# Expert tiles of one size, against full tiles and pairs of half tiles

## The edit

The 39 tiles of 256 rows become 25 full tiles and 11 pairs: a pair is a tile of two halves of 128 rows, each with an expert of its own. The order is 5 full tiles, 11 pairs, 20 full tiles. A pair's rows come by two DMAs, its first layer is 96 products of 128 columns, and its gelus, affine steps and biases are done by halves. Its two adds are ordered one after the other, as both halves may hold the same token. Behind the last pair the sum so far is copied to the output, and the 20 full tiles left add straight into the output. The table is planned in three parts for two.

```diff
+FULL_TILES, PAIRS = 25, 11
+PAIR_END = EARLY_TILES + PAIRS
-    NT = (2 * T) // TILE + E - 1
+    NT = FULL_TILES + PAIRS
+    SLOTS = FULL_TILES + 2 * PAIRS
...
+        def half_slot(j, s):
+            return j * 2 + (FULL_TILES - 2 * EARLY_TILES + s)
+        def experts_of(eng, j, pair):
+            return [load_expert(eng, half_slot(j, s)) for s in range(2)] if pair else [load_expert(eng, slot_of(j))]
...
+            def load_halves(j, par):
+                for s in range(2):
+                    n = half_slot(j, s)
+                    at = sp.value_load(tile_row[0:1, bass.ds(n, 1)], min_val=0, max_val=E * REGION)
+                    sp.dma_start(rows_r[par][:, s, :], rows_dram[bass.ds(at, P), :]).then_inc(rows_in[par], 16)
...
-            over_tiles(sp, more_rows)
+            over_pairs(sp, lambda j, par: more_rows(j, par, True))
+            sp.wait_ge(tables, 4)
+            for j in range(PAIR_END - 2, PAIR_END + 2):
+                more_rows(j, j % 2)
+            sp.wait_ge(y_added, 32 * PAIR_END)
+            sp.dma_start(out_v, acc_dram[0:T, :]).then_inc(out_stored, 16)
+            over_late(sp, more_rows, PAIR_END + 2)
             sp.wait_ge(x2_stored, 16 * B)
             sp.wait_ge(y_added, 16 * 2 * NT)
-            sp.dma_start(out_v, acc_dram[0:T, :]).then_inc(out_stored, 16)
             sp.wait_ge(out_stored, 16)
...
                 for s in range(2):
-                    pool.indirect_dma_start(acc_dram[:, :], bass.IndirectOffsetOnAxis(ap=y_idx[par][:, s:s + 1], axis=0),
+                    if pair and s == 1:
+                        pool.wait_ge(y_added, 32 * j + 16)
+                        settle(pool)
+                    pool.indirect_dma_start(to, bass.IndirectOffsetOnAxis(ap=y_idx[par][:, s:s + 1], axis=0),
                                             y_out[par][:, s, :], None, compute_op=ALU.add).then_inc(y_added, 16)
...
+            pool.wait_ge(out_stored, 16)
+            with pool.Fori(0, (NT - PAIR_END) // 2) as i:
+                add_rows(i * 2 + PAIR_END, 0, out_v)
+                add_rows(i * 2 + PAIR_END + 1, 1, out_v)
...
# gelus, on ScalarE
+                        for s, e in enumerate(experts):
+                            cols = slice(i * TILE + s * wide, i * TILE + (s + 1) * wide)
+                            last = act.activation(hid[:, m, cols], bank_h[m][:, cols], ACT.Gelu,
+                                                  bias=b1_s[:, bass.ds(e * HC + 2 * m + i, 1)], scale=1.0 / W_SCALE)
...
# first layer, on TensorE
+                        for s, e in enumerate(experts):
+                            rows = slice(s * wide, (s + 1) * wide)
+                            pairs = []
+                            for c in range(DC):
+                                at = e * (DC * H) + c * H + (2 * m + i) * P
+                                pairs += three(w1_hi[:, bass.ds(at, P)], w1_lo[:, bass.ds(at, P)], z_hi[:, c, rows], z_lo[:, c, rows])
+                            last = products(bank_h[m][:, i * TILE + s * wide:i * TILE + (s + 1) * wide], pairs)
...
# rows_split, on VectorE
+                    for s, e in enumerate(experts):
+                        col = bass.ds(e * DC + c, 1)
+                        last = v.tensor_scalar(z_aff[:, c, s * wide:(s + 1) * wide], bank[:, c * TILE + s * wide:c * TILE + (s + 1) * wide],
+                                               els_s[:, col], elb_s[:, col], ALU.mult, ALU.add)
...
-            plan_others()
+            plan_halves()       # 18 linked steps, and plan() of the 22 half tiles
...
+            tile(3, 1, (False, True))
+            plan_late()         # 1 linked step, and plan() of the 20 full tiles
+            tile(4, 0, (False, True))
+            over_pairs(v, lambda j, par: tile(j, par, (True, True)))
```

More of the change, by code:

```diff
@@ L44, in build @@
     HC = H // P
-    NT = (2 * T) // TILE + E - 1
+    NT = FULL_TILES + PAIRS
+    SLOTS = FULL_TILES + 2 * PAIRS
+    assert (2 * T - E * (TILE - 1) + TILE - 1) // TILE >= FULL_TILES
+    assert (2 * T - FULL_TILES * TILE + E * (P - 1)) // P <= 2 * PAIRS
     REGION = T + TILE
@@ L308, in over_batches, with over_pairs, over_late, slot_of @@
             body(B - 1, (B - 1) % 2)
-        def over_tiles(eng, body):
-            assert (NT - 2 - EARLY_TILES) % 2 == 0
-            with eng.Fori(0, (NT - 2 - EARLY_TILES) // 2) as i:
+        def over_pairs(eng, body):
+            with eng.Fori(0, (PAIRS - 3) // 2) as i:
                 body(i * 2 + EARLY_TILES, EARLY_TILES % 2)
                 body(i * 2 + EARLY_TILES + 1, 1 - EARLY_TILES % 2)
+            body(PAIR_END - 3, (PAIR_END - 3) % 2)
+        def over_late(eng, body, first):
+            with eng.Fori(0, (NT - 2 - first) // 2) as i:
+                body(i * 2 + first, first % 2)
+                body(i * 2 + first + 1, 1 - first % 2)
+        def slot_of(j):
+            return j if isinstance(j, int) and j < EARLY_TILES else j - PAIRS
+        def half_slot(j, s):
+            return j * 2 + (FULL_TILES - 2 * EARLY_TILES + s)
+        def load_expert(eng, n):
+            return eng.value_load(tile_expert[0:1, n:n + 1] if isinstance(n, int) else tile_expert[0:1, bass.ds(n, 1)], min_val=0, max_val=E - 1)
+        def experts_of(eng, j, pair):
+            return [load_expert(eng, half_slot(j, s)) for s in range(2)] if pair else [load_expert(eng, slot_of(j))]
+        def rows_loaded(j, par, pair):
+            if pair:
+                return j * 16 - 16
+            if isinstance(j, int) and j < EARLY_TILES:
+                return (j // 2 + 1) * 16
+            return j * 8 + 16 - 8 * par + 16 * (PAIRS // 2 + par)
         def is_single(j):
@@ L451, in load_rows, with more_rows @@
                 sp.dma_start(rows_r[par][:, :, :], rows_dram[bass.ds(at, TILE), :].rearrange("(s p) n -> p s n", p=P)).then_inc(rows_in[par], 16)
-            def more_rows(j, par):
+            def load_halves(j, par):
+                for s in range(2):
+                    n = half_slot(j, s)
+                    at = sp.value_load(tile_row[0:1, n:n + 1] if isinstance(n, int) else tile_row[0:1, bass.ds(n, 1)], min_val=0, max_val=E * REGION)
+                    sp.dma_start(rows_r[par][:, s, :], rows_dram[bass.ds(at, P), :]).then_inc(rows_in[par], 16)
+            def more_rows(j, par, pair=False):
                 sp.wait_ge(zT_mm, j + 1)
@@ L457, in more_rows @@
                 settle(sp)
-                load_rows(j + 2, par)
+                if pair:
+                    load_halves(j + 2, par)
+                else:
+                    load_rows(slot_of(j + 2), par)
             sp.wait_ge(tables, 1)
@@ L609, in _, with add_rows @@
             scale_of_z(B - 1)
-            def add_rows(j, par):
+            def add_rows(j, par, to, pair=False):
                 pool.wait_ge(y_done, j + 1)
@@ L618, in add_rows @@
                 for s in range(2):
-                    pool.indirect_dma_start(acc_dram[:, :], bass.IndirectOffsetOnAxis(ap=y_idx[par][:, s:s + 1], axis=0),
+                    if pair and s == 1:
+                        pool.wait_ge(y_added, 32 * j + 16)
+                        settle(pool)
+                    pool.indirect_dma_start(to, bass.IndirectOffsetOnAxis(ap=y_idx[par][:, s:s + 1], axis=0),
                                             y_out[par][:, s, :], None, compute_op=ALU.add).then_inc(y_added, 16)
             pool.wait_ge(x2_stored, 16 * B)
-            add_rows(0, 0)
+            add_rows(0, 0, acc_dram[:, :])
             scatter(B - 1)
[L625 to L629, removed]
+            add_rows(1, 1, acc_dram[:, :])
+            for j in range(2, EARLY_TILES):
+                add_rows(j, j % 2, acc_dram[:, :])
+            add_rows(EARLY_TILES, EARLY_TILES % 2, acc_dram[:, :], True)
+            with pool.Fori(0, (PAIRS - 1) // 2) as i:
+                add_rows(i * 2 + EARLY_TILES + 1, 1 - EARLY_TILES % 2, acc_dram[:, :], True)
+                add_rows(i * 2 + EARLY_TILES + 2, EARLY_TILES % 2, acc_dram[:, :], True)
+            pool.wait_ge(out_stored, 16)
+            with pool.Fori(0, (NT - PAIR_END) // 2) as i:
+                add_rows(i * 2 + PAIR_END, 0, out_v)
+                add_rows(i * 2 + PAIR_END + 1, 1, out_v)
             pool.wait_ge(y_added, 32 * NT)
@@ L745, in rows_high, with gelus @@
                 act.activation(z_hi[:, :, :], z_aff[:, :, :], ACT.Copy).then_inc(z_hi_done, 1)
-            def gelus(j):
-                e = act.value_load(tile_expert[0:1, j:j + 1] if isinstance(j, int) else tile_expert[0:1, bass.ds(j, 1)], min_val=0, max_val=E - 1)
+            def gelus(j, pair=False):
+                experts = experts_of(act, j, pair)
+                wide = TILE // len(experts)
                 for m in range(HC // 2):
@@ L793, in _, with tile @@
             gelus(3)
-            def tile(j):
-                gelus(j + 1)
+            def tile(j, pair=False):
+                gelus(j + 1, pair)
                 rows_high(j + 2)
@@ L800, in _ @@
```

(96 more changed lines are left out.)

27 lines of the change are left out of this document (13 added, 14 removed).

## What the kernel has to compute

```python
x = x + jnp.tanh(g_xattn[0]) * _L0_xattn_ref(_layernorm(x), ctx_768, Wq, Wk, Wv, Wo, bo)
# the expert part, on _layernorm(x):
logits = _ln(xf, router_ln_scale, router_ln_bias) @ router_w.T + router_b
topw, topi = jax.lax.top_k(jax.nn.softmax(logits), 2)
topw = topw / jnp.sum(topw, axis=-1, keepdims=True)
gates = jnp.zeros((T, 8)).at[jnp.arange(T)[:, None], topi].set(topw)
def expert(ls, lb, W1, B1, W2, B2):
    h = jax.nn.gelu(_ln(xf, ls, lb) @ W1.T + B1, approximate=False)
    return h @ W2.T + B2
out = jnp.einsum('te,etd->td', gates, jax.vmap(expert)(...))
x = x + jnp.tanh(g_ffn[0]) * out
```

## Where the time went without the edit

| | |
|---|---|
| time, median of 3 runs | 908.28 us (907.48 to 908.33) |
| span of the profiled execution | 902.8 us |
| busy share: PE, PEld, DVE, ACT, POOL | 84%, 69%, 75%, 51%, 37% |
| 600 to 700 us: PE, PEld, DVE, ACT, POOL busy | 100.00, 90.04, 74.17, 35.90, 28.45 us |
| granted clock of TensorE, 600 to 700 us | 1.00 |
| gelu, 128x256, mean of one (L754) | 473 ns |
| adds into `acc_rows`, issue to landing (L619) | 3.6 / 3.8 / 4.0 us min, median, max |

### One profiled run, no edit

The page is one execution under the profiler, slowest core; times in us unless marked ns, Lnnn a source line. Parts: engine busy times, 40 slices in busy tenths (PEclk is TensorE's granted clock), DMA queues, the critical chain, the costliest instruction groups (busy, mean ns, idle before and its releaser), DMA issues.

```text
span 902.8 us, 24328 instructions
## 1 busy us (share of the span) xinstructions
PE 754.5 (84%) x7280; PEld 618.5 (69%) x7281; DVE 675.3 (75%) x1560; ACT 456.8 (51%) x972; POOL 337.1 (37%) x309
## 2 busy tenths in 40 slices
PE   3688878687778878674778999999999999999990
PEld 1456665555556655553667899899899998999980
DVE  4678787789878898988568777777777777777750
ACT  2477867577676858575445333333333333333310
POOL 4132555454636464623315433222222222323321
PEclk9799999799999989866899999999999999999995
DMA  6514433526161615355416323322232333223226
GB/s 171 170 36 123 127 128 79 161 73 164 58 180 55 177 72 141 108 165 172 144 41 184 54 48 49 51 47 47 47 47 47 47 53 52 47 47 48 39 29 200
DMA packets 69173, 84.15 MB, mean 93 GB/s; under 512 B 7152, under 2 KB 63216, under 8 KB 68912
## 3 DMA queue, kind: packets, MB, share of 16 engines
q1 hardware_dynamic: 54576, 63.19, 24.5%
q0 software_dynamic: 14384, 19.02, 12.8%
q10 hardware_dynamic: 144, 1.05, 0.4%
HBM read 45.05 MB, written 29.79 MB: 83 GB/s over the span
## 4 chain that ended last, share of the span: by engine, by line
PE 51%; DVE 16%; issue 12%; ACT 6%; POOL 6%; DMA 4%; SPq 2%; DVEq 1%; POOLq 0%; ACTq 0%
PE psum L812 46%; PE psum L836 2%; SPq L436 2%; DMA arena<-arena 2%; POOL expert_rows L561 2%; PE psum L961 2%; DVE arena L1248 2%; ACT arena L690 1%; DVE neg_max L1342 1%; DMA stage<-in_w2T 1%; PE psum L896 1%; DVE late L1066 1%; ACT arena L705 1%; DVE late L1390 1%; POOL rs L522 1%
## 5 line engine op out<-in xcount | busy, mean ns | idle before, releaser
L619 POOL DMA_INDIRECT acc_rows<-y_out,y_idx x78 | 124.9, 1601 | 309.2 <-DVE y_out L1409 256.6
L812 PE MATMUL psum<-arena,late 128*128 x1872 | 211.9, 274 | 7.1 <-DVE arena L1277 4.2
L754 ACT ACTIVATE late<-psum,b_s 128x256 f32<-128x256 f32 x312 | 129.7, 473 | 147.0 <-PE psum L812 146.5
L812 PEld LDWEIGHTS psum<-arena,late 128*128 128x128 f16 x1872 | 183.5, 98 | 29.3 <-issue 7.8
L812 PE MATMUL psum<-arena 128*128 128x64 f16 (+1 forms) x1792 | 148.8, 231 | 49.9 <-DVE arena L1248 42.7
L812 PE MATMUL psum<-z_hi,w_hi 128*128 128x256 f16 x624 | 170.8, 274 | 6.5 <-ACT late L754 5.9
L812 PE MATMUL psum<-z_lo,w_hi 128*128 128x256 f16 x624 | 170.7, 274 | 0.0
L812 PE MATMUL psum<-z_hi,w_lo 128*128 128x256 f16 x624 | 170.7, 274 | 0.0
L812 PEld LDWEIGHTS psum<-arena 128*128 128x128 f16 x1792 | 91.3, 103 | 91.8 <-issue 37.0
L690 ACT ACTIVATE arena<-psum,neg_max 128x512 f32<-128x512 f32 x128 | 88.4, 690 | 55.6 <-DVE neg_max L1342 55.4
L1390 DVE TENSOR_TENSOR late<-late 128x512 f16<-128x512 f32 x156 | 107.8, 694 | 5.1
(11 more groups left out here) (181 smaller groups left out, 1063.9 us busy)
## 6 DMA issues: line engine op xcount, KB each, us to landing
arena<-arena SPq DMA_DIRECT2D x96, 128.0 KB, 2.4
rows_r<-expert_rows SPq DMA_DIRECT2D x39, 260.0 KB
stage<-in_w1T SPq DMA_DIRECT2D x16, 512.0 KB, 6.0
stage<-in_w2T SPq DMA_DIRECT2D x16, 512.0 KB, 3.9
arena<-in_x SPq DMA_DIRECT2D x8, 512.0 KB, 5.5
late<-in_x SPq DMA_DIRECT2D x8, 512.0 KB, 4.0
acc_rows<-late SPq DMA_DIRECT2D x8, 512.0 KB, 3.0
arena<-in_ctxT SPq DMA_DIRECT2D x8, 384.0 KB, 5.9
```

The costliest lines, as they stand in the source:

```text
L619: pool.indirect_dma_start(acc_dram[:, :], bass.IndirectOffsetOnAxis(ap=y_idx[par][:, s:s + 1], axis=0), y_out[par][:, s, :], None, compute ...
L754: last = act.activation(hid[:, m, i * TILE:(i + 1) * TILE], bank_h[m][:, i * TILE:(i + 1) * TILE], ACT.Gelu, bias=b1_s[:, bass.ds(e * HC + ...
L812: last = pe.matmul(dst, a, b_, start=start and i == 0, stop=stop and i == len(pairs) - 1)
```

## Expected

Behind the first tiles TensorE was taken to bound the kernel. From 908.3 us, less 32.8 (tiles) and 15.2 (copy), plus 4.5 (planning), 9 (pair waits) and 3 (stall), came 877 us, range 864 to 902 us.

## Measured

Slower: a run takes 1.5% more time than it did.

The changed kernel took 920.61 us (median of 4 runs, 918.42 to 924.08) beside 907.88 us of the kernel before in the same rounds: the ratio is 1.0153, with a 95% interval of 1.0122 to 1.0184. It is 1.5% slower, clear of the noise. The span of its profiled execution is 916.7 us.

What follows compares the result with a forecast made beforehand.

Steps and rivals of the forecast that it cites:

- TensorE bounds the tiles at 10.92 us, three fewer save 32.8 us: Whole tile loop: TensorE takes 10.92 us a tile, and 36 passes of 39 take off 32.8 us.
- A narrow product needs hardly more than its columns, so the products themselves should cost no more: Pair's first layer: 96 products of 128 columns cost no more than 48 of 256; no time added.
- The way to the other side that was named: Pair's first layer: register-addressed products issue only every 0.10 us, 9.6 us for 5.2, about 925 us; slower had chance 0.08.
- 0.8 us of new wait in each pair between the last gelu and the next first product, 9 us in all: Between a tile's last gelu and the next first product: 0.8 us more wait a pair, 9 us for 11 pairs.
- The terms named for the 0.8: In that stretch: four short gelus 0.4 us, four z_aff steps 0.35, second expert's register 0.2, against 0.3 of room.
- the second expert's register at 0.2: Between last gelu and next first product: a second expert's register adds 0.2 us in each pair.
- The ordered adds of a pair, 9.2 us, fit under a tile: Pair's output adds: two landings of 3.8 us and two starts of 0.8 make 9.2 us, hidden under a tile.
- The copy leaves the end, 15.2 us: End of the kernel: the copy of the sum into the output no longer stands there, saving 15.2 us.
- A stall of 3 us once, as the next rows stand behind the copy: At the copy's new place: it shares the queue with the next tile's rows, costing 3 us once.
- 4.5 us of planning: Planning on VectorE: some 23 more small linked steps at about 0.20 us add 4.5 us.
- the sum of 877 us: Whole kernel: the predicted time, all savings and costs added; chance 0.90 of being faster.

## Looking back

### Why the prediction was wrong

The main cause of the slowdown: in the first layer of a pair TensorE's sequencer is slower than the array. It has 64 register instructions to do between 96 products, to turn the experts' numbers into weight addresses. That layer took 8.1 us for 5.24 of a full tile, and because the sequencer was hardly ever ahead, the loading of the two experts' numbers ahead of the second layer stood open as well (0.9 to 1.2 us, for 0.2 to 0.6 where the sequencer keeps up). A pair took 15.9 us for 10.92 of a full tile. With the address additions for six products done side by side ahead of the six (hoisted), and so fused from 63 register instructions to 16, in a version with byte addresses, the same products took 5.54 us for 7.79, a pair 12.2 us, and the kernel fell from 1.0051 to 0.9740 of the kernel before (909.3 to 882.3 us). With the addresses in the pairs' first layer fixed when the program was built it took 881.1 us.

A number that fits all of it, as an estimate: 12 products of 64 columns with fixed addresses took 0.51 us in attention before the change, and each of them lasts 0.19 us, so they started (0.51 - 0.19) / 11 = 29 ns apart. If the sequencer needs that much for a product, 96 take 2.8 us, and the 5.3 left of 8.12 are 83 ns for each of 64 register instructions; for the 63 shorter ones (7.79 us) 80 ns each. At 83 ns the 32 instructions of a first layer of narrow products in the kernel before give 2.8 + 2.7 = 5.4 us, about the array's pace, and a tile there was 11.05 us for 10.92; the 16 of the hoisted version give 4.1 us, hidden under the array's 5.54; a full tile's 32 beside 48 wide products give 1.4 + 2.7 = 4.1 us, hidden under 5.24. The instructions themselves last 32 and 46 ns in the trace, so about half of the 83 ns comes on top. Whether that half is the wait of the product that uses the new address, or falls on any product behind a register instruction, stays open: the additions to a spare register that were to show it were not in the programs that ran. Nor is it shown whether the number of register instructions counts or their places between the products, as the hoist changed both.

Point by point:

- "TensorE bounds the tiles at 10.92 us, three fewer save 32.8 us": held. Full tiles take 10.48 + 0.44 us in the changed kernel too.
- "A narrow product needs hardly more than its columns, so the products themselves should cost no more": this step failed: the 96 narrow products took 8.1 us for the 5.24 of 48 wide ones. Undoing its cost by the hoist takes the kernel from 1.0153 to 0.9740 of the kernel before, some 37 us, which is more than the 31 us that the change was to win in all. The row it rested on, 12 products of 64 columns in 0.51 us, is of products with addresses fixed when the program was built. For the array the step is right: with fixed addresses 96 took 5.54 us, 55 to 56 ns apart.
- The way to the other side that was named, 0.10 us for each register-addressed product and 925 us, came close (85 ns, 920.6 us), at a chance of 0.08. That the total came so close is in part luck: the first layer cost less than named, 2.9 us more than a full tile's and not 4.4, and 1.1 to 2.0 us of "issue" stood in a pair where it had 0.8 us of wait. Its mechanism was half right: holding the address in a register costs nothing (a first layer took 5.55 us with one such address for all products, 5.54 with fixed ones); computing new ones between the products does (8.12 us). Nothing in the profile before excluded it, and the line of the products there already showed what could be counted: 115 fused and 51 single register instructions in 40 us.
- "0.8 us of new wait in each pair between the last gelu and the next first product, 9 us in all": the wait exists, but lay hidden under the slow first layer. With the additions hoisted it showed: TensorE waited for z_lo 6.5 us in all for the 9, 0.6 in a pair, and the "issue", 2.9 of the 3.3 us of it ahead of the pairs' second layers, wasn't in the sum. A pair there is 1.3 us longer than a full tile (12.2 for 10.92), 0.3 of it as 96 narrow products take 5.54 us for 5.24. The terms named for the 0.8 (0.4 + 0.35 + 0.2, less 0.3 of room) give 0.65. One of them was too small, the second expert's register at 0.2: VectorE stood idle for 1.11 us ahead of z_aff, with the loading of experts' numbers in its queue, where it was 0.48 us in a full tile before. The affine steps took 1.36 us for 0.99, as estimated.
- "The ordered adds of a pair, 9.2 us, fit under a tile": held. None of TensorE's waits among the pairs names them.
- "The copy leaves the end, 15.2 us": 11.5 us by the tails of the two traces, 11.9 us with the copy alone put back. Its mechanism held. The span ends 7.6 us after the start of the last indirect add now, while before the copy was issued 3.8 us after it; the trace doesn't name what fills the last 3.8 us.
- "A stall of 3 us once, as the next rows stand behind the copy": it came, at 0.4 us, and the two passes around it were 1.2 us longer in all.
- "4.5 us of planning": 3.5 us in one pass of the changed kernel (3.5 to 5.0 in five other versions with pairs), but by another way. TensorE's wait grew by 1.9 us only, from 1.4 to 3.3; the rest came as the granted clock was 0.78 behind it (490 to 495 us) and 48 products took 7.08 us for 5.4. That the size fits is luck. A second part of the planning, 3 us at 509 us, hid under a pair's slow first layer; in the hoisted version TensorE waited 1.8 us for z_lo behind it.

With pairs at the 12.2 us that the hoisted version shows, the measured terms give 907.9 - 32.8 - 11.9 + 3.5 + 1.2 + 11 x 1.3 = 882 us, and 0.9740 of 907.9 is 884. So the sum of 877 us was sound to some 7 us for a kernel in which the sequencer keeps up; about half of that is the copy, worth 11.9 us and not 15.2.

### What to carry to other kernels

Where a matmul's operand is addressed through a register, count the register instructions on the sequencer's own rows, in the form in which they ran (fused or single), before making matmuls smaller or more numerous: here 32 of them hid under 48 products of 256 columns, and 64 didn't under 96 of 128. If they don't hide, compute a group's addresses side by side ahead of the group: here that took a first layer from 7.79 to 5.54 us. And take a product's cost from a row with the same kind of address, not only of the same width.

An idle instruction put in to measure a cost may never run, as in three programs here: look for its line in the trace before reading the time.

### What the runs showed of the hardware

- A register instruction between two matmuls lasted 32 ns (single) or 46 ns (fused) on TensorE's sequencer in the changed kernel. As an estimate, from the first layers of 8.12 us with 64 of them and 7.79 with 63 and from 29 ns for a product, each took 80 to 83 ns of the sequencer's time where matmuls with new addresses followed.
- A fused instruction of four additions took 55 ns, less than two single ones of 32, and served six products (hoisted version, 16 in a first layer).
- 96 products of 128 columns whose weights come from one register-held address ran as fast (5.55 us) as with fixed addresses (5.54 us).
- Loading an expert's number from SBUF into a register took TensorE's sequencer 0.30 us in the changed kernel (TENSOR_LOAD, median 300 ns), and the array stood idle for 0.9 to 1.2 us ahead of a pair's second layer, where two such loads and their 4 register instructions stood.
- In the changed kernel the granted clock was 0.78 from 490 to 495 us, behind 3.3 us in which TensorE stood idle, and 48 products took 7.08 us; in the kernel before it was 1.00 from 482 to 495 us, behind 1.4 us, and the same 48 took 5.44. With the copy at the end it was 0.83 from 562 to 572 us, behind a stand of 1.46 us, and 48 products took 7.10 us, so no length of idle time is shown to decide it.
